# Reordered end of a fused cross-attention and expert kernel, with unread matmuls beside the last scores

## The chip, the cores and the metric

The kernel runs on one core of one Trainium2 chip. The metric is the device time of one execution in microseconds (us). The core has five engines that run their own instruction streams and wait for each other by semaphores: TensorE (PE, with its weight loads listed as PEld), VectorE (DVE), ScalarE (ACT), GpSimd (POOL) and SyncE (SP, which here only issues DMAs).

## The reference: what is computed

```python
x = x + xattn(ctx_1024, layernorm(x))       # 16 heads of 16, 8 batches of 512 rows of 256
x = x + ffn(layernorm(x))
# xattn: softmax(q k^T) v per head, plus its own input, then a layernorm with gamma, beta
def ffn(x, gate_w, expert_w):               # 8 experts, each 256 x 256
    chosen = argmax(einsum('bsh,eh->bse', x, gate_w))
    return x + einsum('bsef,bse->bsf', einsum('bsh,efh->bsef', x, expert_w), one_hot(chosen))
```

So each of the 4096 rows goes through attention, two layernorms with sums around them, and the one expert that its gate picks.

## The kernel before

Attention is tiled by **groups**: group G (0 to 31) is four heads of one batch. For each group TensorE makes the maximum matmuls (`score`, L1378, 16 of them, two banks at a time), VectorE reduces them to row maxima (`row_maxima`, L972), and a shift made of the maxima goes through DRAM into two extra rows of the operands (`high_shift` on ScalarE, L772; `low_shift` on GpSimd, L609). Then TensorE makes the shifted scores (`shifted`, L1498), ScalarE takes their exponential (`exponent`, L833), and TensorE multiplies by the values (`attend`, L1509). The maximum matmuls of group G + 2 are issued beside the shifted scores of group G, so groups 30 and 31 have none beside them (`mx`, L1553). The four score matmuls of a head use one half of the array's rows; a maximum matmul beside them is of a head whose operands lie on the other half (`mx_head`, L412). In group 31 the loops are exchanged: key tile outside, head inside, and the attends follow each key tile (`values_in`, L88).

After a group comes one **tile** T of 128 rows (32 in all, T as the group). Its z is copied by ScalarE (`take_zT`, L825), transposed by VectorE (`token_major`, L1050), divided and added to the tile by GpSimd (`add_z`, L653), and its layernorm is made: sums by ScalarE or, for tiles 28 and 29, by VectorE (`y_bn`, `y_aggr`), scale and rows by GpSimd (`y_scale`, L675; `make_x1`, L686). Tiles 30 and 31 are done by VectorE alone (`last_z`, L1209; `last_row`, L1222), with a square root by ScalarE (`tail_std`, L883). A finished tile goes through a **gate entry** on TensorE (`gate_entry`, L1525) and a copy on ScalarE (`take_entry`, L859): entry n transposes tile n, makes the gate scores of tile n - 1 and, once a batch, the ranks of its rows among the experts. VectorE chooses the expert (`choose`, L1137) and makes the destination of each row (`settle`, L1140), and GpSimd scatters the rows to a DRAM area sorted by expert (`scatter`, L697).

The **last stage** reads the sorted rows back in 40 slots of 128 rows, handled in pairs q = 0 to 19. Pairs 0 to 7 are taken from what the first six batches filled (`early_tables`, L1149); the others are counted after the last batch (`count_blocks`, L1234; `place_slots`, L1254). For a pair: SyncE loads it (`load_row`, L551), VectorE sums it (`row_moments`, L1322), ScalarE takes the square root (`take_std`, L887), VectorE inverts it (`row_scales`, L1301), ScalarE normalises the rows (`normalize`, L894), TensorE transposes them (`transpose_rows`, L1578), ScalarE copies (`copy_xfT`, L902), TensorE multiplies by the expert of each slot (`mix`, L1594, whose column start is a register loaded by `first_columns`, L1589), VectorE adds the row itself (`complete`, L1326), and GpSimd stores both slots to their places with an indirect DMA each (`store_rows`, L734). GpSimd's queue is: scatter of batch 6, stores of pair 0, scatter of batch 7, stores of pairs 1 to 19.

The order of the work on every engine is written out by hand, one block for each engine, and each engine runs its block strictly in that order. The diff touches the ends of those blocks: GpSimd L711 to L745, ScalarE L909 to L936, VectorE L1202 to L1368, TensorE L1552 to L1628.

## Time and profile before

| | us |
|---|---|
| median of 3 runs (lowest, highest) | 563.66 (562.67, 565.68) |
| profiled execution, its own time | 562.46 |
| its span, first to last instruction | 560.7 |
| TensorE busy | 512.7 (91%) |
| VectorE busy | 470.8 (84%) |
| ScalarE busy | 414.2 (74%) |
| GpSimd busy | 276.0 (49%) |
| mean granted TensorE clock | 0.95 of full |

All times inside the profile count from the first instruction of the span. A timeline row gives start, duration, engine, line of the code, operation, output and inputs; a bracket at its end says how long the engine had stood idle before it and what ended that. Rows of the same kind that follow each other are merged, with their count. A row of stretches gives, for each engine, the time that it was busy (and its instructions), then TensorE's granted clock as a share of full speed, the DMA share and rate. A busy TensorE is not TensorE at its peak, since matmuls are pipelined.

### The profile page before, as it was taken

Reading aid. Unit: us, or ns where it says so; the run is one execution under the profiler, and the core shown is the slowest. Engines: PE = TensorE matmul, PEld = TensorE weight load, DVE = VectorE, ACT = ScalarE, POOL = GpSimd, SP = SyncE. Lnnn points to the kernel's source line nnn. Section 1 sums busy time; section 2 is a strip of 40 time slices with the busy share of each in tenths; the row PEclk is TensorE's granted clock in tenths of the full one; section 3 lists DMA queues with packets and bytes.
Section 4 is the critical chain, followed back from the end, with each engine's and each line's share of the span. In section 5 each row is a group of like instructions: output and inputs, shape, how many; then the busy total and the mean of one; then the engine's idle time right before and its main releaser. Section 6 shows DMA issues by size and latency. Waiting matters only on the chain.

```text
span 560.7 us, 10524 instructions
## 1 busy us (share of the span) xinstructions
PE 512.7 (91%) x2972; PEld 275.8 (49%) x2972; DVE 470.8 (84%) x854; ACT 414.2 (74%) x875; POOL 276.0 (49%) x473
## 2 busy tenths in 40 slices
PE   4899997989999999999999999999999999668881
PEld 3788885434334444444444444444444433456670
DVE  5998976967999999999999999999999965776650
ACT  5456564356889898998899898889898987356650
POOL 9213111400353455554654575576555567267763
PEclk9899999557999999999999999999999999699996
DMA  8699984622345322333332444343333123226620
GB/s 257 219 338 337 339 283 159 177 63 73 91 116 137 90 82 82 116 99 92 99 112 79 127 126 124 101 136 111 103 113 111 26 68 104 76 86 188 179 97 28
DMA packets 64503, 74.93 MB, mean 134 GB/s; under 512 B 22078, under 2 KB 39870, under 8 KB 64448
## 3 DMA queue, kind: packets, MB, share of 16 engines
q1 hardware_dynamic: 60992, 65.86, 39.1%
q0 software_dynamic: 3456, 8.41, 4.1%
q8 instruction: 24, 0.39, 0.3%
q14 instruction: 31, 0.25, 0.2%
HBM read 46.95 MB, written 28.33 MB: 134 GB/s over the span
## 4 chain that ended last, share of the span: by engine, by line
PE 77%; issue 6%; DVE 5%; POOL 4%; SPq 3%; DMA 2%; ACT 2%; POOLq 0%; DVEq 0%; ACTq 0%
PE ps L1520 21%; PE ps L1396 20%; PE ps L1375 14%; PE ps L1506 13%; PE ps L1427 2%; PE ps L1532 2%; PE ps L1536 2%; PE ps L1586 2%; SPq L476 1%; PE ps L1432 1%; PE ps L1444 1%; DMA work<-in_x 1%; ACT xfT L907 1%; SPq L492 1%; DVE row_max L977 1%
## 5 line engine op out<-in xcount | busy, mean ns | idle before, releaser
L977 DVE TENSOR_REDUCE row_max<-ps 128x2 f32<-128x1024 f32 x256 | 305.0, 1207 | 25.9 <-PE ps L1396 21.4
L845 ACT ACTIVATE work<-ps 128x512 f32<-128x512 f32 x512 | 274.2, 602 | 40.5 <-PE ps L1506 37.1
L1506 PE MATMUL ps<-q_op,k_op 50*128 50x512 f32 x512 | 208.3, 470 | 4.6 <-DMA q_op<-sh_scr 2.2
L1396 PE MATMUL ps<-k_op,q_op 48*128 48x512 f32 x512 | 180.5, 462 | 4.6 <-DVE row_max L977 4.0
L1396 PEld LDWEIGHTS ps<-k_op,q_op 48*128 48x128 f32 x512 | 80.0, 195 | 130.0 <-DVE row_max L977 96.4
L1520 PE MATMUL ps<-work,v_aug 128*32 128x512 f32 x1024 | 138.2, 614 | 0.8
L1506 PEld LDWEIGHTS ps<-q_op,k_op 50*128 50x128 f32 x512 | 93.7, 191 | 45.9 <-ACT work L845 27.8
L611 POOL TENSOR_TENSOR shift_parts<-maxT,shift_parts 128x32 fp32r<-128x32 f32 x32 | 8.2, 255 | 105.4 <-ACT shift_parts L776 105.4
L1375 PE MATMUL ps<-v_all,xfT 128*128 x160 | 41.3, 404 | 9.7 <-ACT xfT L907 8.3
L738 POOL DMA_INDIRECT out<-q_free,work x40 | 39.5, 987 | 16.1 <-issue 9.6
L701 POOL DMA_INDIRECT sorted_scr<-rows,work x32 | 32.8, 1025 | 19.1 <-DVE work L1131 11.5
L1520 PEld LDWEIGHTS ps<-work,v_aug 128*32 128x32 f32 x1024 | 21.5, 108 | 36.4 <-issue 22.9
L607 POOL TENSOR_TENSOR ctx_parts<-work,ctx_parts 128x1024 fp32r<-128x1024 f32 x7 | 16.8, 2394 | 45.1 <-ACT ctx_parts L782 45.1
L1061 DVE STREAM_TRANSPOSE zt<-zT 128x256 f32<-128x256 f32 x64 | 38.6, 607 | 0.0
L1375 PEld LDWEIGHTS ps<-v_all,xfT 128*128 128x128 f32 x160 | 29.9, 196 | 17.6 <-issue 14.0
L763 ACT ACTIVATE parts<-ps,bias_q 128x512 fp32r<-128x512 f32 x16 | 10.3, 687 | 25.7 <-PE ps L1375 25.7
L679 POOL TENSOR_SCALAR rs<-mv 128x1 f32<-128x1 f32 x28 | 5.4, 192 | 45.6 <-ACT work L857 45.1
L1375 PE MATMUL ps<-xfT_lo,ctx_parts 128*128 128x256 f32 x128 | 25.2, 297 | 1.6 <-DVE wv_lo L988 1.6
L866 ACT ACTIVATE work<-ps 128x264 f32<-128x264 f32 (+4 forms) x34 | 13.1, 386 | 17.6 <-PE ps L1536 12.8
L907 ACT ACTIVATE xfT<-ps 128x512 f32<-128x512 f32 x20 | 11.9, 597 | 18.6 <-PE ps L1586 18.4
L1318 DVE TENSOR_TENSOR q_free<-ps,k_free 128x512 f32<-128x512 f32 x18 | 12.4, 691 | 15.2 <-PE ps L1375 15.2
L673 POOL TENSOR_TENSOR weights<-weights,beta_bc 128x256 f32<-128x256 f32 x32 | 23.8, 743 | 0.0
(180 smaller groups left out, 711.5 us busy)
## 6 DMA issues: line engine op xcount, KB each, us to landing
op_scr<-parts SPq DMA_DIRECT2D x32, 512.0 KB, 4.0
q_op<-op_scr SPq DMA_DIRECT2D x64, 128.0 KB, 2.6
k_op<-op_scr SPq DMA_DIRECT2D x64, 128.0 KB, 2.7
k_free<-sorted_scr SPq DMA_DIRECT2D x36, 128.5 KB, 2.4
work<-in_ctxT SPq DMA_DIRECT2D x8, 512.0 KB, 5.7
work<-in_x SPq DMA_DIRECT2D x8, 512.0 KB, 6.2
q_op<-op_scr SPq DMA_DIRECT2D x64, 64.0 KB, 2.6
k_op<-op_scr SPq DMA_DIRECT2D x64, 64.0 KB, 2.7
```

Source lines behind the costliest of these rows:

```text
L607: nc.gpsimd.tensor_tensor(ctx_lo[j], ctx_in[j], ctx_hi[j].bitcast(F32), ALU.subtract).then_inc(ctx_low, 1)
L673: nc.gpsimd.tensor_tensor(x_res[T % XR], x_res[T % XR], beta_bc[:, :], ALU.add).then_inc(x_beta, 1)
L701: nc.gpsimd.indirect_dma_start(sorted_scr, bass.IndirectOffsetOnAxis(ap=dest[:, b % 2, t:t + 1], axis=0), rows[:, TT * b + t, :], None).th ...
L738: nc.gpsimd.indirect_dma_start(out_rows, bass.IndirectOffsetOnAxis(ap=out_at[:, i % RR:i % RR + 1], axis=0), results[i % RR], None, bounds ...
L845: nc.scalar.activation(probs[slot], st_bank("st", G, h, kt), ACT.Exp).then_inc(exp_done, 1)
L907: nc.scalar.activation(xfT[:, i].rearrange("p j c s -> p (j c s)"), ps[:, XFT_BANKS[i], :], ACT.Copy).then_inc(xfT_copied, 1)
L977: nc.vector.reduce_max(row_max[:, i, at:at + 2], mx_bank(G, unit), AX_X).then_inc(max_done, 1)
L1061: nc.vector.transpose(zt[:, i, half, :], zT[:, i, :].rearrange("p (a c) -> p c a", c=DH)[:, half]).then_inc(zt_done, 1)
L1375: ins = nc.tensor.matmul(dst, l, r, start=(n == 0), stop=(n == len(pairs) - 1))
L1396: ins = nc.tensor.matmul(mx_bank(G, unit)[:, second, :], q_op[rows_of, pair, qt * P:(qt + 1) * P], k_op[rows_of, pair, :], start=True, sto ...
L1506: nc.tensor.matmul(bank, k_op[rows_of, pair, kt * P:(kt + 1) * P], q_op[rows_of, pair, :], start=True, stop=True).then_inc(st_ready, 1)
L1520: ins = nc.tensor.matmul(ps[2 * DH * h:2 * DH * (h + 1), ZT_BANK, :], v_aug[:, G % 2, kt, h, :], probs[slot_of[G, h, kt]], start=(kt == 0) ...
```

## The change

Two things are edited. First, the order of the ends. Tile 29 is moved to `last_z` and `last_row` on VectorE, and the scales of tiles 29 and 30 come from GpSimd (`tail_rstd`), that of tile 31 alone from ScalarE's square root. The first two pairs of slots are scaled and normalised by GpSimd (`first_rows`). ScalarE starts its end with a square root of a constant that nobody reads, then the last copy of z. VectorE sums pairs 6 and 7 ahead of the last `settle`, and completes pair 1 after it. TensorE loads the expert starts of a pair behind the mix of the pair before, and transposes both first pairs ahead of the first mix. Second, 15 maximum matmuls each are issued beside the scores of groups 30 and 31 into banks 2 to 5 (`unread_score`), after all maxima are done; no engine reads what they write.

```diff
--- before.py
+++ after.py
...
     ES = ET - E
-    EQ, FS = ES // 2, NS - ES
+    EQ, FS, FQ = ES // 2, NS - ES, 2
     EG = TT * EB + 9
...
                     make_x1(G - 3)
-                if G >= 2:
+                if 2 <= G < GALL - 1:
                     add_z(G - 2)
-                if G >= GALL - 2:
+                if G == GALL - 2:
                     y_scale(G - 2)
...
+            def tail_rstd(T):
+                i = T % 2
+                pool.wait_ge(y_var, T + 1)
+                pool.wait_ge(x1_done, T - 1)
+                nc.gpsimd.tensor_scalar(rs3[:, i, 2:3], mv3[:, i, 1:2], EPS, None, ALU.add).then_inc(y_eps, 1)
+                pool.wait_ge(y_eps, T + 1)
+                nc.gpsimd.tensor_tensor(rs3[:, i, 0:1], rs3[:, i, 2:3], neg_half[:, 0:1], ALU.pow).then_inc(y_rstd, 2)
+
+            def first_rows():
+                pool.wait_ge(row_var, FQ)
+                nc.gpsimd.tensor_scalar(std4[:, 0:FQ, :], mv4[:, 0:FQ, :, 1], EPS, None, ALU.add).then_inc(first_eps, 1)
+                pool.wait_ge(first_eps, 1)
+                nc.gpsimd.tensor_tensor(rs4[:, 0:FQ, 0, :], std4[:, 0:FQ, :],
+                                        neg_half[:, :].rearrange("p (a j) -> p a j", a=1).broadcast_to([P, FQ, 2]), ALU.pow).then_inc(first_rstd, 1)
+                pool.wait_ge(first_rstd, 1)
+                for q in range(FQ):
+                    for j in range(2):
+                        nc.gpsimd.tensor_scalar(xf[q][:, j, :], row_in[2 * q + j][:, 0:D], mv4[:, q, j, 0:1], rs4[:, q, 0, j:j + 1],
+                                                ALU.subtract, ALU.mult).then_inc(xf_done, 1)
+
+            tail_rstd(NT - 3)
+            first_rows()
             add_beta(GALL - 1)
+            tail_rstd(NT - 2)
...
                 slots = slice(first % SR, (end - 1) % SR + 1)
-                nc.scalar.activation(std4[:, slots, :], mv4[:, slots, :, 1], ACT.Sqrt, bias=eps[:, 0:1]).then_inc(row_std, end - first)
+                nc.scalar.activation(std4[:, slots, :], mv4[:, slots, :, 1], ACT.Sqrt, bias=eps[:, 0:1]).then_inc(row_std, end - (first if first > FQ else 0))
...
-            tail_std(NT - 2)
-            take_std(0, 4)
+            nc.scalar.activation(std[:, 0, 0:1], eps[:, 0:1], ACT.Sqrt)
             take_zT(GALL - 1)
             take_entry(NT - 3)
-            normalize(0)
+            copy_xfT(0)
             take_entry(NT - 2)
-            copy_xfT(0)
+            take_std(FQ, 4)
+            copy_xfT(1)
             tail_std(NT - 1)
-            normalize(1)
+            normalize(2)
             take_entry(NT - 1)
-            copy_xfT(1)
+            copy_xfT(2)
             take_entry(NT)
-            normalize(2)
+            normalize(3)
             take_entry(NT + 1)
-            copy_xfT(2)
-            normalize(3)
+            take_std(4, EQ)
             copy_xfT(3)
-            take_std(4, EQ)
-            for q in range(4, EQ - 2):
-                normalize(q)
-                copy_xfT(q)
-            normalize(EQ - 2)
-            for q in range(EQ - 2, PQ):
+            normalize(4)
+            for q in range(4, PQ):
                 copy_xfT(q)
...
                     normalize(q + 1)
-                if q + 2 < PQ:
+                if EQ <= q + 2 < PQ:
                     take_std(q + 2, q + 3)
...
             y_aggr(NT - 4)
-            for step in range(3):
-                token_major(GALL - 3, step)
-            y_bn(NT - 3)
-            y_aggr(NT - 3)
-
             def last_z(G):
...
                 row = normed[:, T, :]
-                dve.wait_ge(y_std, T - NT + 3)
                 dve.wait_ge(x1_done, T)
-                nc.vector.reciprocal(rs3[:, i, 0:1], rs3[:, i, 2:3]).then_inc(y_inverse, 1)
+                if T < NT - 1:
+                    dve.wait_ge(y_rstd, 2 * (T + 1))
+                else:
+                    dve.wait_ge(y_std, 1)
+                    nc.vector.reciprocal(rs3[:, i, 0:1], rs3[:, i, 2:3]).then_inc(y_inverse, 1)
                 nc.vector.scalar_tensor_tensor(row, row, mv3[:, i, 0:1], gamma_bc[:, :], ALU.subtract, ALU.mult).then_inc(u_done, 1)
...
                 dve.wait_ge(x_beta, T + 1)
-                dve.wait_ge(y_inverse, T - NT + 3)
+                if T == NT - 1:
+                    dve.wait_ge(y_inverse, 1)
                 nc.vector.scalar_tensor_tensor(row, row, rs3[:, i, 0:1], x_res[T % XR], ALU.mult, ALU.add).then_inc(x1_done, 1)
...
                     dve.wait_ge(row_std, q - SR + 1)
-                    dve.wait_ge(row_scale, q - SR + 1)
+                    dve.wait_ge(xf_done, 2 * (q - SR + 1))
                 carry_wait_dve()
...
                     dve.wait_ge(xf_done, 2 * (end - SR))
-                nc.vector.reciprocal(rs4[:, slots, 0, :], std4[:, slots, :]).then_inc(row_rstd, end - first)
+                nc.vector.reciprocal(rs4[:, slots, 0, :], std4[:, slots, :]).then_inc(row_rstd, end - (first if first > FQ else 0))
                 dve.wait_ge(row_rstd, end)
                 nc.vector.scalar_tensor_tensor(rs4[:, slots, 1, :], mv4[:, slots, :, 0], -1.0, rs4[:, slots, 0, :],
-                                               ALU.mult, ALU.mult).then_inc(row_scale, end - first)
+                                               ALU.mult, ALU.mult).then_inc(row_scale, end - (first if first > FQ else 0))
...
+            def turn(G):
+                for step in range(3):
+                    token_major(G, step)
+
+            turn(NT - 3)
+            last_z(NT - 3)
             row_moments(0)
             row_moments(1)
-            for step in range(3):
-                token_major(GALL - 2, step)
-            last_z(GALL - 2)
+            last_row(NT - 3)
+            turn(NT - 2)
+            last_z(NT - 2)
             for step in range(5):
...
             row_moments(2)
+            last_row(NT - 2)
             row_moments(3)
-            last_row(NT - 2)
-            row_scales(0, 4)
-            for step in range(3):
-                token_major(GALL - 1, step)
-            last_z(GALL - 1)
+            turn(NT - 1)
             for step in range(3):
                 settle(B - 2, step)
+            last_z(NT - 1)
+            row_scales(FQ, 4)
             last_row(NT - 1)
...
                 choose(B - 1, step)
-            complete(1)
+            row_moments(6)
+            row_moments(7)
             for step in range(3):
                 settle(B - 1, step)
-            row_moments(6)
-            row_moments(7)
+            count_blocks()
             row_scales(4, EQ)
-            count_blocks()
+            complete(1)
+            place_slots()
             complete(2)
-            place_slots()
             for q in range(3, EQ - 3):
...
                     ins.then_inc(scores_ready, 1)
+
+            def unread_score(G, unit, second):
+
+                pe.wait_ge(max_done, 2 * HG * GALL)
+                g, head = G % NG, mx_head(unit)
+                qt = 2 * (unit % 2) + second
+                rows_of = slice(HALF * (head % 2), HALF * (head % 2) + ROWS)
+                pair = PAIRS * g + head // 2
+                nc.tensor.matmul(ps[:, 2 + 2 * (head % 2) + second, :], q_op[rows_of, pair, qt * P:(qt + 1) * P], k_op[rows_of, pair, :],
+                                 start=True, stop=True)
...
                         score(G + 2, unit, second)
+                    elif unit < 2 * HG - 1 or not second:
+                        unread_score(G, unit, second)
...
                     shifted(GALL - 1, h, kt)
+                    if h < HG - 1 or kt < TT - 1:
+                        unread_score(GALL - 1, 2 * h + kt % 2, kt // 2)
                 for at in values_in(GALL - 1, kt):
...
             gate_entry(NT - 3)
-            gate_entry(NT - 2)
             pe.wait_ge(max_done, 2 * HG * GALL)
...
             pe.wait_ge(experts_added, KC * E)
-            columns = {0: first_columns(0), 1: first_columns(1)}
+            columns = first_columns(0)
             transpose_rows(0)
-            mix(0, columns[0])
+            transpose_rows(1)
+            gate_entry(NT - 2)
+            mix(0, columns)
+            columns = first_columns(1)
             gate_entry(NT - 1)
-            transpose_rows(1)
+            transpose_rows(2)
             gate_entry(NT)
-            columns[2] = first_columns(2)
-            mix(1, columns[1])
+            mix(1, columns)
+            columns = first_columns(2)
             gate_entry(NT + 1)
-            transpose_rows(2)
             transpose_rows(3)
             for q in range(2, PQ):
+                mix(q, columns)
                 if q + 1 < PQ:
-                    columns[q + 1] = first_columns(q + 1)
-                mix(q, columns[q])
+                    columns = first_columns(q + 1)
                 if q + 2 < PQ:
...
```

## Rows read from the trace of the kernel before

**Rows 1.** Busy time by stretch: length, then each engine (instructions), clock, DMA

```profile
...
440.20:451.68 11.48, 11.43 (x73) 4.99 (x74) 11.12 (x18) 10.16 (x24) 5.13 (x10) 1.00 0.07 16
451.68:463.58 11.90, 10.54 (x55) 3.87 (x56) 5.68 (x25) 11.00 (x26) 8.01 (x12) 1.00 0.25 72
474.00:480.00 6.00, 4.20 (x37) 1.75 (x36) 5.60 (x25) 3.24 (x7) 1.99 (x3) 1.00 0.40 117
480.00:486.00 6.00, 2.46 (x10) 1.97 (x10) 4.32 (x16) 3.17 (x9) 1.03 (x1) 0.52 0.16 53
471.67:496.01 24.34, 17.34 (x102) 11.53 (x94) 17.95 (x78) 11.92 (x27) 10.03 (x13) 0.79 0.27 87
...
```

**Rows 2.** Timeline of GpSimd, 454 to the end: start, duration, line, [idle before]

```profile
...
454.01 0.26 POOL L611 TENSOR_TENSOR shift_parts<-maxT,shift_parts 128x32 fp32r<-128x32 f32 x1 [2.77 <-ACT shift_parts L776]
...
465.80 0.56 POOL L684 TENSOR_TENSOR rs<-rs,neg_half 128x1 f32<-128x1 f32 x1
466.47 0.56 POOL L690 TENSOR_SCALAR rows<-rows,rs 128x256 f32<-128x256 f32 x1
...
467.92 0.73 POOL L695 TENSOR_TENSOR rows<-rows,weights 128x256 f32<-128x256 f32 x1
...
468.97 0.73 POOL L673 TENSOR_TENSOR weights<-weights,beta_bc 128x256 f32<-128x256 f32 x1
...
496.29 0.97 POOL L701 DMA_INDIRECT sorted_scr<-rows,work  x1 [2.63 <-DVE work L1131]
...
501.37 1.00 POOL L738 DMA_INDIRECT out<-q_free,work  x1 [0.31 <-DVE work L1299]
...
503.97 0.99 POOL L738 DMA_INDIRECT out<-q_free,work  x1 [0.30 <-issue]
...
515.59 0.99 POOL L738 DMA_INDIRECT out<-q_free,work  x1 [0.30 <-issue]
...
552.08 0.99 POOL L738 DMA_INDIRECT out<-q_free,work  x1 [0.30 <-issue]
...
```

**Rows 3.** Timeline of VectorE, 450 to 496

```profile
...
450.87 1.21 DVE L977 TENSOR_REDUCE row_max<-ps 128x2 f32<-128x1024 f32 x1
...
471.67 0.72 DVE L1279 BATCH_NORM_STATS2 v_all<-k_free 128x6 f32<-128x256 f32 x2
...
473.52 1.08 DVE L1061 STREAM_TRANSPOSE zt<-zT 128x256 f32<-128x256 f32 x2
...
475.51 0.84 DVE L1218 TENSOR_TENSOR rows<-rows,z_sb 128x256 f32<-128x256 f32 x1
...
480.33 0.48 DVE L1232 SCALAR_TENSOR_TENSOR rows<-rows,rs,weights 128x256 f32<-128x256 f32 x1
...
483.04 0.42 DVE L1218 TENSOR_TENSOR rows<-rows,z_sb 128x256 f32<-128x256 f32 x1
...
486.10 0.16 DVE L1227 RECIPROCAL rs<-rs 128x1 f32<-128x1 f32 x1 [1.42 <-ACT rs L885]
...
494.77 0.69 DVE L1318 TENSOR_TENSOR q_free<-ps,k_free 128x512 f32<-128x512 f32 x1 [1.46 <-PE ps L1375]
...
495.82 0.19 DVE L1131 TENSOR_REDUCE work<-work 128x4 int32<-128x32 f32 x1
...
```

**Rows 4.** Timeline of TensorE, 450 to 508

```profile
...
450.53 1.11 PE L1506 MATMUL ps<-q_op,k_op 50*128 50x512 f32 x3
...
474.64 2.78 PE L1520 MATMUL ps<-work,v_aug 128*32 128x512 f32 x24
...
486.02 3.78 PE L1375 MATMUL ps<-v_all,xfT 128*128 x8 [0.77 <-ACT xfT L907]
...
507.73 1.99 PE L1375 MATMUL ps<-v_all,xfT 128*128 x8 [0.78 <-ACT xfT L907]
...
```

**Rows 5.** Timeline of ScalarE: the last copy of z

```profile
...
480.17 0.58 ACT L831 ACTIVATE zT<-ps 128x512 f32<-128x512 f32 x1
...
```

**Rows 6.** Page, costliest groups: the real maximum matmuls, busy and mean ns

```profile
...
L1396 PE MATMUL ps<-k_op,q_op 48*128 48x512 f32 x512 | 180.5, 462 | 4.6 <-DVE row_max L977 4.0
...
```

More of the change, by code:

```diff
@@ L379, in xattn_ffn_kernel @@
         row_std = sem("row_std")
+        first_eps = sem("first_eps")
+        first_rstd = sem("first_rstd")
         row_rstd = sem("row_rstd")
```

## The prediction

> **What bounds the kernel now.** The page's first part calls TensorE the busiest engine of the whole span, but the diff touches only what comes after the maxima of the last group, so that share decides nothing here. I cut the last 110 us into stretches first: TensorE's granted clock is 1.00 from 474 to 480 and averages 0.52 from 480 to 486, and one stretch, from the slot sums at 471.67 to 496.01, has VectorE busy for only 17.95 of 24.34 us and TensorE for 17.34 [rows 1]. No engine is full there; a chain is. Then I read the timelines, engine by engine.
>
> GpSimd first, from the end backwards [rows 2]. Its last store starts at 552.08 and ends at 553.07; the other 7.6 us of the span are the landing and the end of the program, which nothing here moves. From 503.97 to 515.59 the stores go out nine steps long without a gap, 11.62 / 9 = 1.291 us each. All 38 stores from 501.37 on, at that pace, need 37 x 1.291 + 0.99 = 48.76 us and took 51.70, so the store queue is the bound of the last stage but for 2.94 us. It opens with the last batch's four scatters, at 496.29, which wait for its destinations: from 496.29 to 501.37 is 5.08 us for those four. **So the end is the start of that scatter plus 53.84 us plus whatever the queue waits.**
>
> VectorE makes the destinations: its reduction at 495.82 releases the scatter [rows 3]. Four long waits lie in that stretch, the first at 486.10 (1.42 us, for a square root on ScalarE) and the last at 494.77 (1.46 us, for a mix); with the two between (1.68 for a mix, 0.68 for a gate copy) 5.24 us in all. The first mix takes 3.78 us and later ones 1.99 [rows 4]. On ScalarE the copy of the last z starts at 480.17 although its products end at 474.64 + 2.78 = 477.42: it stands in order behind the square root of slots 0 to 3 [rows 4, 5].
>
> **The change, part by part.** Sums are against the profiled execution, 562.46 us (span 560.7); the median of the runs shown is 563.66, 1.2 above it.
>
> *Unread matmuls, 15 in each of the last two groups.* The first waits for all 256 maxima, and it is queued behind the first score of group 30. That score starts at 450.53, the last maximum ends at 450.87 + 1.21 = 452.08 [rows 3, 4]. TensorE is in order, so the second and third scores, due at about 450.9, wait behind it: 1.2 us. Who waits for them is ScalarE, and behind its fourth exponential stands the copy that releases GpSimd's low part at 454.01 [rows 2]; GpSimd then runs without a wait to tile 28, whose x1 ends at 467.92 + 0.73 = 468.65. I move all of that by 1.2. The matmuls themselves are put on the row half that the score beside them leaves free. The nearest row: from attend to attend group 29, with 16 real maximum matmuls, takes 11.48 us and group 30, without any, 11.90 [rows 1]. So 0 for group 30, and 0.1 for each of the three in group 31 after which an attend follows: products end at 477.42 + 1.2 + 0.3 = 478.9. Bounds: nothing, where TensorE makes up the wait; above, 30 at a serial 0.46 each (the mean of the real ones [rows 6]), 13.9.
>
> *Tile 29 goes from GpSimd to VectorE.* GpSimd loses a multiply, an add and the three steps of x1; it keeps an epsilon add and the power (0.9 together), after tile 28 (469.85), the values copy and one beta add (1.05 with its 0.73 [rows 2]): its scale stands at 471.8. VectorE has the tile's sums by about 469.4, for its transposes need only tile 28's products, and slots 0 and 1 are summed beside that wait; the last row of tile 29 starts at 471.85, where before the sums of slots 0 and 1 began at 471.67.
>
> *First four rows normalised by GpSimd.* An epsilon add and a power (0.9), then four rows at 0.56 and a small gap each [rows 2], 3.4 us, about 472 to 475.4, then a beta add and tile 30's scale, ready by 477.1; VectorE asks for it at 478.4 (from 471.85: a last row 1.0, a turn 1.4, a z with its sums 2.1, the choice 1.05, a pair's sums 0.95). Cover 1.3 us; without it VectorE waits. TensorE needs the rows only after 479, so ScalarE's two normalisations cost nothing where they go. Beside this work VectorE's adds are slower: the z add with GpSimd busy took 0.84, with GpSimd idle 0.42 [rows 3]. I take the slow value for tile 30. By the Trainium skill (SBUF — State Buffer, Who interferes with whom) a VectorE instruction with two SBUF inputs and a GpSimd instruction that reads SBUF exclude each other for a whole instruction, which speaks against this move; by that, two blocked instructions would add some 1.1 us where the row gives 0.55.
>
> *VectorE's chain.* From 471.67 to 496.01 there are 24.34 us, less 5.24 of waits = 19.1 of work and small gaps. Out: the sums of slots 0 and 1 (473.52 - 471.67 = 1.85 [rows 3]) and slot pair 1's completion (0.75), which now follows. In: the last row of tile 29 (two at 0.48, 1.0) and the sums of pairs 6 and 7 (1.9, as for 0 and 1), now ahead of the settling. 471.85 + 19.1 - 2.6 + 2.9 = 491.25. The waits: turning tile 31 needs its z at 480.4, and ScalarE, free of the square root, has it at 478.9 + 0.6 = 479.5: none. The square root of tile 31: about 0.4. The first mix starts behind two register loads, two pairs of transposes and a gate entry, about 482.8, and at the full clock is done at 484.8, before VectorE asks (486.6). Gate entries 31 to 33 come out about 0.5 us before they are asked for. Together 0.6: destinations at 491.9, scatter at 492.2, against 496.29: **4.1 us**.
>
> *The queue after it.* TensorE's expert starts are now loaded during a mix, not between transposes and mix; at 507.73 TensorE had idled 0.78 [rows 4]. Mixes then follow each other at 1.99 + 0.6. Pair 2 is complete at 499.1, its store slot is 492.2 + 5.08 + 2.58 = 499.9; pair 3 is complete at 499.9, slot 502.4; rows of pair 8 load after the scatter has landed, mix 8 starts near 509, slot 515. Results stay ahead, so the 2.94 us of queue waits go. What is late next is the queue itself, and it cannot be filled more than full.
>
> Sum: 4.1 + 2.9 = 7.0; 562.46 - 7.0 = 555.5, and 1.2 for the median less rounding: **556.5**.
>
> **The rivals.** *The clock falls all the same.* Before, it falls in the stretch from 480 and stays at the lower of its two levels, 1.2 of 2.4 GHz, through the first mix [rows 1, 4]. The unread matmuls end by 477 and fill no later hole; in the new order TensorE is without work from about 492.1 to 495.4, while the tables are counted. For it: a hole of that kind let it fall before. Against: the hole before the first mix shrinks to about 1 us. Price: 3.78 - 1.99 = 1.79 for each of some three mixes, 5.4, less the 3 us by which results are ahead: 2.4, so 559.0. The Trainium skill (TensorE: Matmul & The Clock Gate, Part 1) makes the slow level the default that activity lifts; it would have this rival happen wherever a hole is long enough.
>
> *The waits come back.* ScalarE, TensorE and GpSimd now hand over in five new places, and each of the 5.24 us of waits may return in a new place; VectorE then reaches the destinations at about 496 as before and only the 2.9 us of the queue are won: 560.7. For it: margins of 0.5 us at the gate entries. Against: the longest waits had a named cause (the square root, the slow mix) that the new order takes out of the way.
>
> *Slower: the unread matmuls are not beside anything.* If each takes TensorE 0.46 us of its own, the products of group 31 end 13.9 us later; 0.9 of that is slack before VectorE asks for z, and 7.0 is won elsewhere: 563.66 + 6.0 = 569.7. It decides from (7.0 + 0.9) / 30 = 0.26 us each. Against it: groups 29 and 30 differ by less than half a microsecond, in the wrong direction [rows 1]; group 31, paced by ScalarE, has never held such matmuls. This is also how the change would not do what it says.
>
> **How the numbers follow.** The forecast 0.60, the clock 0.20, the waits 0.13, slower 0.05, 0.02 for anything else. About 0.5% (2.8 us) is what a measurement can tell from no change, so faster means under 560.8. Faster: 0.60 + 0.20 + half of the waits' case = 0.87; within it 0.08; slower 0.05. The range starts at 553.0: no wait at group 30 (1.2), no slow adds (0.5), and the spread of the runs (1 to 2 us); it ends at 560.8, with the clock's case whole and half of the waits' case.
>
> **What would show it.** Right: last maximum at 452, TensorE's second score of group 30 right behind it; last z copied near 479.5; first mix at 1.99 us near 483; the last scatter near 492; stores 1.29 us apart with hardly a wait up to 546; span 553.7. Wrong: a granted clock of 0.5 between 480 and 505, waits over 1 us on VectorE between 472 and 492, scores of group 30 over 0.5 us apart, or stores that wait for results.

## The result, and the profile after

The median of 20 executions is 560.0 us (554.51 to 564.66), of the kernel before beside it 564.73 (20 executions): a ratio of 0.9921, 95% interval 0.9894 to 0.9949, faster by 0.8%. Ratios and their intervals, here and below, leave out executions more than 1.5% above the fastest of their kernel. The forecast was 556.5, a gain of 7.0; the gain is 4.7, and 560.0 lies inside the range, 0.8 us below its upper end. The profiled execution took 561.42 us, with a span of 559.6: slower than the median, and the only one of the twenty whose timeline is known.

The same stretches do not begin at the same time in two profiles: near 100 us, ahead of everything that the diff touches, the granted clock falls in both kernels for a length that differs between executions, and shifts all that follows (in two profiles of one kernel, e6 and e11 below, the same shift on GpSimd came at 439.24 and at 447.70). So I anchor on the low shift of group 30 (442.54 us before, 443.16 after), which no edit precedes. From there the span lasts 118.16 us before and 116.44 after; the last batch's first scatter comes at 53.75 before [rows 2] and 54.83 after, 1.1 us **later** instead of 4.1 sooner; the 38 stores take 51.70 before and 48.74 after.

Busy time by stretch after, as in [rows 1] (length, engines with instructions, granted clock, DMA):

```profile
440.00:450.00 10.00, 9.97 (x68) 4.57 (x71) 9.63 (x14) 9.24 (x23) 3.89 (x9) 1.00 0.07 18
452.00:453.50 1.50, 0.73 (x8) 0.37 (x12) 1.42 (x8) 0.89 (x3) 0.00 (x0) 1.00 0.00 0
454.00:458.00 4.00, 4.00 (x20) 1.64 (x16) 3.56 (x17) 2.54 (x8) 1.19 (x3) 0.50 0.03 4
466.00:470.00 4.00, 4.00 (x16) 1.42 (x16) 0.60 (x3) 2.17 (x4) 2.88 (x7) 0.50 0.38 100
471.00:486.00 15.00, 13.95 (x105) 5.40 (x103) 11.88 (x41) 11.31 (x22) 10.39 (x14) 1.00 0.27 72
```

The last column but two is the clock. It is full up to 453.5 and at the lower of its two levels (1.2 of 2.4 GHz) from 454 to 470, in groups 30 and 31, where the kernel before had 1.00 from 440 to 476:

```profile
440.00:476.00 36.00, 33.66 (x210) 13.32 (x212) 23.53 (x66) 30.19 (x67) 23.16 (x40) 1.00 0.25 67
```

In the changed kernel TensorE is busy for all of those 4 us stretches: work at half speed. Its timeline after, as in [rows 4]:

```profile
450.59 0.49 PE L1540 MATMUL ps<-q_op,k_op 50*128 50x512 f32 x1
...
452.77 0.50 PE L1432 MATMUL ps<-k_op,q_op 48*128 48x512 f32 x1 [1.22 <-DVE row_max L997]
...
453.43 1.66 PE L1554 MATMUL ps<-work,v_aug 128*32 128x512 f32 x8
...
467.61 1.93 PE L1554 MATMUL ps<-work,v_aug 128*32 128x512 f32 x8
...
483.45 2.78 PE L1554 MATMUL ps<-work,v_aug 128*32 128x512 f32 x24
...
488.42 1.97 PE L1399 MATMUL ps<-v_all,xfT 128*128 x8
491.86 0.44 PE L1566 MATMUL ps<-identity,rows 128*128 128x128 f32 x2 [1.47 <-DVE rows L1251]
...
493.66 1.97 PE L1399 MATMUL ps<-v_all,xfT 128*128 x8
...
501.78 1.11 PE L1624 MATMUL ps<-identity,v_all 128*128 128x128 f32 x4 [3.82 <-ACT v_all L924]
502.69 3.02 PE L1399 MATMUL ps<-v_all,xfT 128*128 x8
```

The second row is the first unread matmul: it waits 1.22 us for the last maximum, as priced. What was not priced follows: the eight attends take 1.66, then 1.93 us, at full clock 1.06. The last products end at 483.45 + 2.78 = 486.23, 43.07 us after the low shift of group 30; before, 34.88 [rows 4]. That is 8.2 us later where the forecast had 1.5. The first mix takes 1.97 where it took 3.78 [rows 4], as forecast. A later wait of 1.47 us leaves the clock full (the product behind it takes 1.97 as well); one of 3.82 us does not (3.02).

VectorE and GpSimd after, as in [rows 2, 3]:

```profile
451.50 1.21 DVE L997 TENSOR_REDUCE row_max<-ps 128x2 f32<-128x1024 f32 x1
...
471.43 1.13 DVE L1081 STREAM_TRANSPOSE zt<-zT 128x256 f32<-128x256 f32 x2 [3.55 <-ACT zT L856]
...
479.18 1.12 DVE L1081 STREAM_TRANSPOSE zt<-zT 128x256 f32<-128x256 f32 x2 [2.00 <-ACT zT L856]
...
481.08 0.66 DVE L1233 TENSOR_TENSOR rows<-rows,z_sb 128x256 f32<-128x256 f32 x1
...
483.26 0.86 DVE L1129 TENSOR_TENSOR picked<-rank_weight,work 128x32 bf16<-128x32 f32 x1
...
497.53 0.19 DVE L1151 TENSOR_REDUCE work<-work 128x4 int32<-128x32 f32 x1
```

```profile
456.65 0.25 POOL L613 TENSOR_TENSOR shift_parts<-maxT,shift_parts 128x32 fp32r<-128x32 f32 x1 [4.78 <-ACT shift_parts L801]
...
478.20 5.14 POOL L751 TENSOR_SCALAR v_all<-k_free,v_all 128x256 f32<-128x256 f32 x4
483.31 0.73 POOL L675 TENSOR_TENSOR weights<-weights,beta_bc 128x256 f32<-128x256 f32 x1
...
484.40 0.56 POOL L740 TENSOR_TENSOR rs<-rs,neg_half 128x1 f32<-128x1 f32 x1
...
497.99 1.09 POOL L703 DMA_INDIRECT sorted_scr<-rows,work  x1 [1.32 <-DVE work L1151]
...
503.25 1.00 POOL L763 DMA_INDIRECT out<-q_free,work  x1 [0.30 <-issue]
...
551.01 0.98 POOL L763 DMA_INDIRECT out<-q_free,work  x1 [0.30 <-issue]
```

The two waits at L1081 are the slow group arriving: the z of tiles 29 and 30 comes late. GpSimd's normalisation of the first four rows (L751) takes 5.14 us, 1.23 each at the median, where the forecast had 0.56. The stores run from 503.25 to 551.99, 48.74 us, with no gap above 0.31: the queue that the forecast drew (48.76).

Two theories then. **A:** the wait of 1.22 us ahead of the unread matmuls lets the clock fall, and that eats a good part of what the new order brings. **B:** the clock falls in those groups by chance, or because maxima are missing there. A third, **C:** the order brings little, and the unread matmuls are what gains.

### The profile page after: what moved, and what is told of

The parts are those of the page before. It is cut to its first block, busy times and chain, and to the rows that moved or that the text cites. A ratio compares the mean times of both kernels' runs of the same rounds, so it can differ in the third digit from the quotient of the medians.

```text
span 559.6 us, 10591 instructions
## 1 busy us (share of the span) xinstructions
PE 517.8 (93%) x3002; PEld 277.6 (50%) x3002; DVE 472.9 (85%) x857; ACT 412.0 (74%) x871; POOL 280.4 (50%) x475
## 4 chain that ended last, share of the span: by engine, by line
PE 75%; DVE 7%; SPq 6%; issue 5%; DMA 4%; POOL 1%; ACT 1%; POOLq 0%; DVEq 0%; ACTq 0%
PE ps L1554 22%; PE ps L1420 19%; PE ps L1540 14%; PE ps L1399 9%; PE ps L1461 2%; PE ps L1566 2%; PE ps L1570 2%; SPq L478 2%; SPq L554 1%; SPq L494 1%; PE ps L1466 1%; PE ps L1478 1%; DMA work<-in_x 1%; DVE row_max L997 1%; PE ps L1432 1%
## 5 line engine op out<-in xcount | busy, mean ns | idle before, releaser
L1540 PE MATMUL ps<-q_op,k_op 50*128 50x512 f32 x512 | 212.4, 475 | 2.4 <-DMA q_op<-sh_scr 1.3
L1554 PE MATMUL ps<-work,v_aug 128*32 128x512 f32 x1024 | 141.3, 627 | 0.8
L1540 PEld LDWEIGHTS ps<-q_op,k_op 50*128 50x128 f32 x512 | 96.4, 195 | 39.3 <-ACT work L870 22.3
L1081 DVE STREAM_TRANSPOSE zt<-zT 128x256 f32<-128x256 f32 x64 | 38.7, 610 | 5.5 <-ACT zT L856 5.5
L1399 PE MATMUL ps<-v_all,xfT 128*128 x160 | 39.0, 389 | 0.0
L658 POOL TENSOR_TENSOR z_sb<-zt,recip 128x256 f32<-128x256 f32 x29 | 18.0, 620 | 8.1 <-DVE recip L1084 6.8
L694 POOL TENSOR_TENSOR rows<-rows,gamma_bc 128x256 f32<-128x256 f32 x29 | 19.9, 686 | 2.4
```

The lines of the kernel that those rows point to most:

```text
L658: nc.gpsimd.tensor_tensor(z_sb[:, i, :, :], zt[:, i, :, 0:DH], recip[:, i, :].rearrange("p (c a) -> p c a", a=1).broadcast_to([P, DH, DH]) ...
L694: nc.gpsimd.tensor_tensor(row, row, gamma_bc[:, :], ALU.mult).then_inc(u_gamma, 1)
L1081: nc.vector.transpose(zt[:, i, half, :], zT[:, i, :].rearrange("p (a c) -> p c a", c=DH)[:, half]).then_inc(zt_done, 1)
L1399: ins = nc.tensor.matmul(dst, l, r, start=(n == 0), stop=(n == len(pairs) - 1))
L1540: nc.tensor.matmul(bank, k_op[rows_of, pair, kt * P:(kt + 1) * P], q_op[rows_of, pair, :], start=True, stop=True).then_inc(st_ready, 1)
L1554: ins = nc.tensor.matmul(ps[2 * DH * h:2 * DH * (h + 1), ZT_BANK, :], v_aug[:, G % 2, kt, h, :], probs[slot_of[G, h, kt]], start=(kt == 0) ...
```

## The experiments

All times of a kernel stand in this table. "30 to 31" is from low shift to low shift; "scatter" and "end" count from the low shift of group 30, in the profiled execution. The ratio is to the kernel before, run beside it.

| kernel | median us | ratio, 95% interval | 30 to 31 | scatter | end |
|---|---|---|---|---|---|
| before | 564.73 | | 11.47 | 53.75 | 118.16 |
| after | 560.00 | 0.9921, 0.9894 to 0.9949 | 13.49 | 54.83 | 116.44 |
| e1 order only | 557.35 | 0.9890, 0.9851 to 0.9928 | 11.46 | 50.96 | 112.58 |
| e2 unread only | 566.15 | 1.0031, 0.9995 to 1.0066 | 13.78 | 56.10 | 121.78 |
| e3 no stall | 557.84 | 0.9902, 0.9864 to 0.9940 | 11.45 | 50.97 | 112.53 |
| e4 group 31 only | 558.24 | 0.9908, 0.9872 to 0.9943 | 11.46 | 50.98 | 112.57 |
| e5 add, multiply | 555.55 | 0.9863, 0.9822 to 0.9903 | 11.45 | 47.86 | 109.44 |
| e6 filled hole | 553.45 | 0.9844, 0.9799 to 0.9889 | 11.45 | 50.65 | 112.26 |
| e7 columns late | 561.67 | 0.9977, 0.9946 to 1.0009 | 11.47 | 52.29 | 117.55 |
| e8 wait only | 569.95 | 1.0097, 1.0067 to 1.0128 | 13.65 | 63.65 | 125.22 |
| e9 two moves | 555.41 | 0.9820, 0.9787 to 0.9853 | 11.47 | 46.84 | 109.27 |
| e10 moves, no unread | 555.04 | 0.9850, 0.9829 to 0.9871 | 11.46 | 47.34 | 109.71 |
| e11 as e6 | 556.99 | 0.9878, 0.9834 to 0.9921 | 11.44 | 49.81 | 111.40 |
| e12 e5 and filled | 553.54 | 0.9819, 0.9775 to 0.9863 | 11.45 | 47.86 | 109.84 |

e6 and e11 are one kernel, and their medians of six differ by 3.5 us: medians order kernels that lie 5 us apart, and the last three columns, free of the early stages, tell the smaller steps.

### The parts of the change: e1 to e4

**e1**: the changed kernel without unread matmuls.

```diff
-                    elif unit < 2 * HG - 1 or not second:
-                        unread_score(G, unit, second)
...
-                    if h < HG - 1 or kt < TT - 1:
-                        unread_score(GALL - 1, 2 * h + kt % 2, kt // 2)
```

> The changed kernel with its new order and without the unread matmuls. Theory A (in the changed kernel the first unread matmul's wait of 1.22 us for the maxima lets the clock fall in group 30, and the time lost there is what the forecast had too much): without that wait the fall is gone, the profile grants 1.00 from 450 to 475, the last scatter starts near 492 and the median is 556 (ratio to before about 0.985). Theory B (the clock falls in groups 30 and 31 by chance, because those groups leave TensorE gaps, with or without the wait): the median is no better than the changed kernel's 560, and the spread is wider, as no matmuls fill the gaps. Theory C (the new order as such gains little, whatever the clock does): above 561.

**e2**: the kernel before with those four lines and `unread_score`, nothing else.

> The kernel before with the 30 unread matmuls and its old order. Theory A: the wait is there, the clock falls in group 30, and with the old order nothing is won: 566 to 569, slower than before by 2 to 4 us. Theory B: the matmuls fill the gaps of groups 30 and 31, so slow executions become fewer: 562 to 563, faster than before by 1 to 2 us. In both the profile shows TensorE idle for about 1.2 us before the first unread matmul.

**e3**: the changed kernel, unread matmuls of group 30 from the second head on, when the maxima are done; that leaves 11 of its 15, not 13 as the expectation says.

```diff
-                    elif unit < 2 * HG - 1 or not second:
+                    elif unit >= 2 and (unit < 2 * HG - 1 or not second):
```

> The changed kernel, but in group 30 the unread matmuls begin with the second head, when the maxima are long done, so that nothing waits for them (13 instead of 15... the first four are left out). Theory A: no idle time of TensorE at 452, granted clock 1.00 from 450 to 480, last scatter near 491.5 and a median of 555.5 to 556.5, with few executions above 559. Theory B: as the changed kernel, 559 to 561, and the clock falls in groups 30 or 31 as often.

**e4**: unread matmuls in group 31 alone (the first two lines of e1's diff removed).

> The changed kernel with unread matmuls beside group 31 only. Theory A: no wait at 452, so as the kernel without the wait, 555.5 to 557. Theory B: group 30 has gaps again and its clock falls by chance: 558 to 562. If it is 3 us or more above the kernel in which only the first four are left out, the matmuls of group 30 hold the clock and are worth having.

Measured: the order alone ends 112.58 us after the low shift, 5.6 sooner than before; e3 and e4 the same. The unread matmuls alone (e2) lengthen group 30 by 2.3 us and end 3.6 later than before in the profile; by the times e2 cannot be told from the kernel before (its interval holds 1). With the wait gone (e3) the granted clock is 1.00 over 46 us that hold both groups:

```profile
440.00:486.00 46.00, 42.03 (x287) 19.16 (x283) 34.03 (x102) 34.98 (x76) 29.34 (x46) 1.00 0.26 69
490.00:494.00 4.00, 4.00 (x16) 3.10 (x17) 2.97 (x18) 1.27 (x5) 1.99 (x2) 0.50 0.27 98
```

So C falls, and the fall in groups 30 and 31 goes with the wait. By the medians the changed kernel is 2 to 3 us above e1 and e3, with intervals that overlap; by one profile of each, 3.9. What the clock did in group 30 in the other executions of the changed kernel, some of which are as fast as e1's, is not recorded.

### The wait by itself: e8

```diff
                     if G + 2 < GALL:
                         score(G + 2, unit, second)
+                    elif unit == 0 and not second:
+                        pe.wait_ge(max_done, 2 * HG * GALL)
```

on e1, so without an unread matmul.

> Edit, on the kernel with the new order and no unread matmul (558.35 us profiled, 557.35 median): TensorE waits, at the place of the first unread matmul in group 30, for the last maximum of group 31, as the changed kernel does; no unread matmul is issued. Theory A (the wait of 1.2 us itself lets the clock fall, and the slow attention that follows costs the time): the granted clock is near 0.5 for over 5 us behind the wait, low shift 30 to low shift 31 takes 13 us or more (11.46 without the wait, 13.49 in the changed kernel), time 559 to 560.5. Theory M (the unread matmuls cost it, beside the wait, by the time they take of TensorE): low shift 30 to 31 within 1.3 us of 11.46, clock 0.9 or more, time 557 to 558.3.

Measured: 569.95, above both and above the kernel before; eleven of the twelve executions lie between 566.5 and 571.6, so the loss is no chance of one profile. TensorE's wait, GpSimd's low shift of group 31 and the clock in e8:

```profile
450.97 0.73 PE L1540 MATMUL ps<-q_op,k_op 50*128 50x512 f32 x2 [1.23 <-DVE row_max L997]
```

```profile
455.03 0.25 POOL L613 TENSOR_TENSOR shift_parts<-maxT,shift_parts 128x32 fp32r<-128x32 f32 x1 [4.96 <-ACT shift_parts L801]
```

```profile
449.00:450.00 1.00, 0.74 (x4) 0.25 (x2) 1.00 (x3) 0.69 (x2) 0.92 (x3) 1.00 0.00 0
450.00:451.00 1.00, 0.03 (x1) 0.04 (x1) 1.00 (x3) 0.89 (x2) 0.07 (x1) 1.00 0.00 0
453.00:493.00 40.00, 38.50 (x139) 12.96 (x135) 15.51 (x61) 19.72 (x41) 21.66 (x32) 0.50 0.24 68
494.00:495.00 1.00, 1.00 (x15) 1.00 (x12) 1.00 (x2) 0.79 (x2) 0.00 (x0) 1.00 0.44 116
```

One wait of 1.23 us, and the clock stays at half for 40 us although TensorE is busy for 38.50 of them; the time is 12.6 us above e1. Theory A holds and M falls, and with it B: in the table's eleven profiles without the wait, low shift to low shift takes 11.44 to 11.47 us, in the three with it (after, e2, e8) 13.49 to 13.78. But A was too small: with the unread matmuls behind the same wait the clock is back after 17 us, at about 470.5, and without them only at 493, when group 31 is over. **The unread matmuls mend most of the harm of the wait that they bring.** Without that wait they bring nothing that e1 and e3 show: the two end alike.

### GpSimd's four rows: e5

On e3; `-mean` is made by one more GpSimd operation on four columns.

```diff
+                nc.gpsimd.tensor_scalar(rs4[:, 0:FQ, 1, :], mv4[:, 0:FQ, :, 0], -1.0, None, ALU.mult).then_inc(first_rstd, 1)
...
-row_in[2 * q + j][:, 0:D], mv4[:, q, j, 0:1], rs4[:, q, 0, j:j + 1], ALU.subtract, ALU.mult)
+row_in[2 * q + j][:, 0:D], rs4[:, q, 1, j:j + 1], rs4[:, q, 0, j:j + 1], ALU.add, ALU.mult)
```

> Edit, on the no-stall kernel (558.44 us profiled, 557.84 median): GpSimd normalises the first four rows in the form it uses for the tiles (add the negated mean, multiply), with one more operation of four columns to negate the means; nothing is moved. Question: in the no-stall kernel the four cost 5.12 us (1.23 each) where the forecast had 0.56 each, and VectorE waited 2.46 us for tile 30's scale behind them. Theory F (the form, subtract then multiply, is what costs 1.23): the four take 2.3 us, the wait of 2.46 us at tile 30's row is under 0.3, the last scatter starts some 2 us sooner after the low shift of group 30 than in the no-stall kernel (51.0 us after it there, so about 48.9), time 555.4 to 556.4. Theory O (the operands cost it: rows that were loaded and moments that lie elsewhere, not the form): still 1.2 each, one operation more, so the wait grows by 0.2 and the time stays at 557.8 to 558.2. Theory Q (the wait is real but what is behind it does not depend on it, since the last destinations wait for TensorE at half clock): the four take 2.3 us, and the time still falls by under 0.7.

The rows, the wait ahead of the gate entry of tile 31 with the second product, and the scatter in e5; then, in e3, the rows, what VectorE waited for (tile 29's scale, tile 30's, the last tallies), and the mix behind which those tallies stood:

```profile
474.73 2.57 POOL L752 TENSOR_SCALAR v_all<-k_free,v_all 128x256 f32<-128x256 f32 x4
...
492.22 1.10 POOL L703 DMA_INDIRECT sorted_scr<-rows,work  x1 [1.34 <-DVE work L1152]
```

```profile
486.09 0.44 PE L1567 MATMUL ps<-identity,rows 128*128 128x128 f32 x2 [2.40 <-DVE rows L1252]
...
487.89 1.97 PE L1400 MATMUL ps<-v_all,xfT 128*128 x8
```

```profile
474.15 5.12 POOL L751 TENSOR_SCALAR v_all<-k_free,v_all 128x256 f32<-128x256 f32 x4
```

```profile
472.64 0.49 DVE L1246 SCALAR_TENSOR_TENSOR rows<-rows,mv,gamma_bc 128x256 f32<-128x256 f32 x1 [1.05 <-POOL rs L740]
...
480.98 0.49 DVE L1246 SCALAR_TENSOR_TENSOR rows<-rows,mv,gamma_bc 128x256 f32<-128x256 f32 x1 [2.46 <-POOL rs L740]
...
494.13 0.19 DVE L1137 TENSOR_TENSOR work<-work,count 128x32 f32<-128x32 f32 x1 [0.82 <-ACT work L891]
```

```profile
489.95 3.76 PE L1399 MATMUL ps<-v_all,xfT 128*128 x8
```

The same four rows in 2.57 us instead of 5.12, and the wait of 2.46 is gone, as is that of 0.82: the second product, at full clock, takes 1.97 instead of 3.76. The scatter is 3.1 us sooner, more than the 2 that F named, and so is the end. Theory F holds: the form (subtract then multiply, with the mean taken from another buffer) cost 1.23 against 0.6. The edit changed the operation and the place of one scalar operand together; which of the two does it stays open.

### The pace of the products: e7

```diff
+                columns = first_columns(q)
                 mix(q, columns)
-                if q + 1 < PQ:
-                    columns = first_columns(q + 1)
```

on e3, and likewise for the first three products.

> Edit, on the no-stall kernel: the reads of the experts' numbers into registers go back to stand directly ahead of their product, behind the transposes (before: columns, product, transposes; here transposes, columns, product). Question: is the part of the gain that the forecast put on the queue of stores (2.94 us of waits inside it) owed to the pace of the products? Theory P (yes): a product every 2.8 to 2.9 us instead of 2.32, the stores wait for VectorE's sums again by 2 to 3 us in all, their 38 last 51 us or more instead of 48.7, time 560 to 561. Rival G (the queue lost its waits because it starts later against the products, whatever their pace): the products go at 2.8, the stores stay at 48.7 to 49.2 us, time within 0.5 of 557.8.

TensorE and GpSimd in e7:

```profile
511.48 1.99 PE L1399 MATMUL ps<-v_all,xfT 128*128 x8 [0.84 <-ACT xfT L932]
...
517.18 1.99 PE L1399 MATMUL ps<-v_all,xfT 128*128 x8 [0.88 <-ACT xfT L932]
```

```profile
514.99 0.98 POOL L763 DMA_INDIRECT out<-q_free,work  x1 [0.73 <-DVE q_free L1337]
...
520.69 0.98 POOL L763 DMA_INDIRECT out<-q_free,work  x1 [0.85 <-DVE q_free L1337]
```

Two products in 517.18 - 511.48 = 5.70 us, 2.85 each, where the changed kernel's follow each other by 2.32 (505.98 to 508.30); the stores wait and take 52.36 us, against 48.71 in e3. P holds: the pace is worth 3.65 us in the queue, more than the 2.96 that the change took out of it. (The end is 5.0 later in all: the scatter is 1.3 later too, behind a first product that took 3.04 us where e3's took 1.97. The median is 3.8 above e3's, 561.67 where P named 560 to 561.)

### The hole behind the first product: e6, e11, e12

```diff
             columns = first_columns(1)
+            for n in range(6):
+                nc.tensor.matmul(ps[:, MIX_BANKS[1], 0:D], xfT[:, 0, 0, 0, :], experts[:, 0, 0:D], start=True, stop=True)
             gate_entry(NT - 1)
```

on e3 (e12: five of them, on e5).

> Edit, on the no-stall kernel: six matmuls of 256 columns whose result is overwritten unread stand on TensorE behind the first product of the experts, in the hole of 3.09 us in which it waits for VectorE's last row. Question: does the half clock that follows that hole (488.9 to 494.7 us: second product 3.76 us where the first took 1.97) cost the chain? Theory C (it does, by the wait of 0.82 us for the last tallies, which come behind that product): clock 1.00 for 486 to 494, second product under 2.1 us, the 0.82 us wait gone, last scatter 0.8 us sooner after the low shift of group 30 (50.2 us), time 556.8 to 557.3. Rival N (the half clock is hidden, as VectorE has other work): no wait changes by over 0.3, time within 0.5 of 557.8. Rival D (the fillers delay the entry of tile 31, which they stand ahead of): the last row's entry comes later and the time is 0.5 to 1.5 above.

> No edit: the no-stall kernel with the six matmuls in the hole once more. Its median of 553.45 us was 4.4 under the no-stall kernel's, but behind the low shift of group 30 its profile was only 0.3 us shorter (112.3 against 112.5); the other 4.8 lie ahead of that shift, in stages that the edit does not touch and where the clock falls for a length that differs from execution to execution. Theory E (that part is chance of the executions): now a median of 556 to 558.5, and the profile again 112 to 112.6 behind the low shift. Rival B (the built kernel is faster there, or the filling works in a way that the one profile does not show): again 552.5 to 554.5.

> Edit, on the kernel with the add-and-multiply form (555.55 us median, 109.4 us behind the low shift of group 30): five matmuls in the hole behind the first product. Theory E (nothing is on the path there): 109.2 to 109.7 behind the low shift, median within 1.2 of 555.5. Rival B (the filling is worth what the earlier median showed): median under 553.

In e6 the clock had already fallen at 478, behind a hole of 1.12 us ahead of the first product (3.66 us), and the scatter came 0.3 us sooner than in e3:

```profile
477.28 0.44 PE L1566 MATMUL ps<-identity,rows 128*128 128x128 f32 x2 [1.12 <-DVE rows L1251]
...
477.92 3.66 PE L1399 MATMUL ps<-v_all,xfT 128*128 x8
```

In e11 it stayed full through the place, and the second product took 1.97 us where e3 took 3.76:

```profile
484.00:488.00 4.00, 2.92 (x20) 2.51 (x19) 3.27 (x13) 1.80 (x5) 0.51 (x1) 1.00 0.37 99
488.00:492.00 4.00, 3.50 (x20) 2.81 (x19) 3.62 (x14) 1.39 (x3) 2.75 (x3) 1.00 0.18 66
```

The scatter then is 1.2 us sooner (49.81), theory C of that run with a little over its 0.8. On e5, where the clock was full there without filling, it brings nothing (109.84 against 109.44). By the median E holds for e11 (556.99), but its profile, 111.40 behind the shift, is below the 112 that E named: the filling brought about 1 us there. e12's median of 553.54 lies between what E and B named; its profile is 0.14 above E's bound and so nearer to E.

### Two moves more: e9 and e10

On e5: `row_moments(2)` ahead of tile 29's last row, and the last `settle` between `row_moments(6)` and `row_moments(7)`. e10 leaves the unread matmuls out as well.

> Edit, on the kernel with the add-and-multiply form (555.63 us profiled, 555.55 median; first scatter of the last batch 47.86 us after the low shift of group 30, end of the span 109.4 us after it): VectorE takes the moments of rows 4 and 5 into its wait of 1.05 us ahead of tile 29's last row, and the last tallies (there from 490.22, asked for at 491.33) between the moments of slots 6 and 7. Theory V (VectorE's chain to the last destinations still sets the start of the queue of stores, and the queue is the end): the scatter 46.0 us after that low shift (0.9 for each move), the stores without waits inside, end 107.6 after it, time 553.5 to 554.2. Rival S (the sums are now late: the slots' third sum waits 0.90 us for TensorE already): the scatter is sooner but the stores wait for VectorE by as much, end within 0.5 of 109.4, time 555 to 555.7. Rival L (the rows of slots 4 and 5 are not loaded yet at that place): VectorE waits for a transfer ahead of tile 29's row, time 556 or more.

> Edit, on the kernel of the two moves: the unread matmuls are left out altogether. Question: once they make no wait, are they worth anything? Theory A (they cost nothing and bring nothing while the clock has no other reason to fall): the end as far after the low shift of group 30 as with them, within 0.5 us, medians within 1 us. Rival H (they hold the clock up in group 31, where it fell for some 3 us without them in one profile and, after a wait, stayed at half for 40 us): the clock falls between group 31 and the products, low shift 30 to the scatter is 1 us or more longer, and single runs lie 5 us and more above the median.

```profile
500.05 0.98 POOL L764 DMA_INDIRECT out<-q_free,work  x1 [1.16 <-DVE work L1319]
```

e9's scatter is 1.0 us sooner, but the third store waits 1.16 us for VectorE, and the end is where it was: rival S. Behind e5 the destinations alone no longer set the end; this store waits for the targets of the first late slots. In e10 the clock fell between 460 and 468 (0.83 and 0.74 of full in the two halves), as in e1 (0.59 from 464 to 468), and nowhere there in e3, e5 and e9:

```profile
460.00:464.00 4.00, 3.07 (x20) 0.87 (x18) 1.09 (x5) 2.93 (x6) 2.90 (x7) 0.83 0.11 33
464.00:468.00 4.00, 3.81 (x22) 1.96 (x18) 3.78 (x15) 1.74 (x4) 3.73 (x7) 0.74 0.44 120
```

In the profiles, the clock thus dips in group 31 where there are no unread matmuls, as H says; e10's scatter and end are 0.4 to 0.5 us later than e9's, which is inside A's bound and under H's 1 us, and e1 lost nothing to e3. H's late single runs did not come.

The fastest by the anchored end are e5, e9, e10 and e12, 109.3 to 109.8; their medians, 553.5 to 555.6, cannot be told apart, and all beat the kernel before by 1.4 to 1.8%.

## Why the prediction was right and wrong

**The queue after it: right.** 48.74 us for 38 stores, forecast 48.76, and by the mechanism named: put the register loads back and the waits return (e7). These 2.96 us the changed kernel keeps in its profile in spite of the slow group.

**Unread matmuls: the step that failed.** That "the second and third scores, due at about 450.9, wait behind it: 1.2 us" was measured as 1.22, and "I move all of that by 1.2" was wrong. The wait has a second price, in the clock: the products of group 31 came 8.2 us later, not 1.5, and the scatter 3.9 us later than with the wait removed (54.83 against 50.97). The forecast looked for the clock's fall only in the last stage, in holes of about 3 us, and took a hole of 1.2 us in the middle of dense work for a plain delay; that the wait alone lets the clock fall is shown by e8. The rival *The clock falls all the same* had the mechanism and the wrong place: the late hole came (TensorE idle 3.82 us up to 501.78) and the clock fell (the next product took 3.02), and the store queue did not notice. That its 559.0 lies nearer to 560.0 than the forecast does is luck. The rival *Slower* had the wrong mechanism (the matmuls do lie beside others: 0 with the wait gone) but roughly the right arithmetic for products 8 us late: 7.0 won, some 7 lost; the anchored profile ends 1.7 sooner.

**First four rows normalised by GpSimd: half its price missed.** Four at 0.56 became four at 1.23, and the power on four columns 1.25 instead of 0.56; the cover of 1.3 us turned into a wait of 2.46 in e3. With the other form the scatter stands at 47.86 after the low shift; the forecast's, without its wait of 1.2, was 492.2 - 1.2 - 442.54 = 48.5. So *VectorE's chain* was sound but for this term. In the changed kernel itself the slow group hid the term: VectorE asked for tile 30's scale at 485.06, just as GpSimd had it, 484.40 + 0.56.

**VectorE's slow adds.** In the changed kernel the z add of tile 30, beside GpSimd's rows, took 0.66, and the last step of the choice, beside GpSimd's beta add at 483.31, 0.86. Such an add takes 0.42 with GpSimd idle [rows 3], and this step took 0.19 in e3: 0.24 and 0.67 more, 0.91 in all. The forecast had taken 0.55. By the Trainium skill (SBUF — State Buffer, Who interferes with whom) such instructions exclude each other, by which the forecast had worked out 1.1; this profile lies nearer to the Trainium skill's rule. But in e3 the same two took 0.45 (at 475.48) and 0.19 (at 477.39) while GpSimd's rows ran from 474.15 to 479.27, so the slowing does not come each time, and what decides it stays open.

**Tile 29** came as forecast: in e3 its scale ended at 472.53, less the 1.53 by which that profile lies later 471.0, against 471.8 - 1.2 = 470.6; VectorE waited 1.05 for it.

**The sum** of 7.0 is about what the order gives without the wait by the medians (e1: 564.43 beside it to 557.35); by the anchored profiles it gives 5.6. That is partly luck: GpSimd's rows were priced too kindly, and the wait's 1.2 was in the sum, which e1 does not have.

**The forecast's own signs** say more than the time. Of its four signs of being wrong three came: scores of group 30 over 0.5 us apart (1.22), a VectorE wait over 1 us between 472 and 492 (2.00 at 479.18), and a clock of 0.50 from 502 to 504; only the stores did not wait. The last scatter came at 497.99, not near 492. The median lies inside the range but 3.5 above the forecast, and the profiled execution, at 561.42, lies outside the range. In that profile the 2.96 us of the queue outweigh the 1.1 by which the scatter is late, and 1.7 remain; why the medians differ by 4.7 is not shown.

## What to carry to other kernels

A wait put on TensorE in the middle of dense work costs more than its length when the clock falls behind it, as it did in the profiles of all three kernels that have this one (after, e2, e8); look for the granted clock in the stretch after every wait that a change adds, however short. Work that is meant to hold the clock must be ready to run where it stands: begun one head later (e3), the unread matmuls cost nothing. Price an operation by a row of the same form, not only of the same shape, and once a queue runs without gaps, what starts the queue is all that is left to gain.

## What the runs showed of the hardware

- TensorE's clock went to half behind an idle time of 1.22 us that followed 10 us with 9.97 busy, behind 1.23 in e8 and in e2, and behind 1.12 in e6. It stayed full behind 1.05 in e3, 1.47 in the changed kernel and 2.40 in e5, and in e10 it fell in a stretch (456 to 468) with no idle time of TensorE above 0.48. So the length of an idle time does not tell by itself whether the clock falls; what does stays open. In e8 it then stayed at the lower level for 40 us, with TensorE busy for 38.50 of them, while with unread matmuls beside the same scores it was back 17 us after its fall. The Trainium skill (TensorE: Matmul & The Clock Gate, Part 1) has a busy TensorE lift its clock; the changed kernel's rose after 16 us in which TensorE was busy throughout (454 to 470), e8's did not in its 40 us.
- On GpSimd four normalisations of 128x256 took 5.12 us as subtract and multiply (e3) and 2.57 as add and multiply (e5, where one scalar operand also moved), and a power took 0.56 us on one column [rows 2] and 1.25 on four.
